# Adding turned states into PSUM with accumulating transposes instead of matmuls with the identity

## The edit

`add_turned` marks its matmuls with the identity as transposes (`is_transpose=True`), still accumulating into `y_ps`. Operands, order and buffers stay.

```diff
@@ add_turned @@
                         last = nc.tensor.matmul(y_ps[:, half, 128 * j:128 * j + 128],
                                                 hct[:, (NT * km + ti) % TURN_SLOTS, j, 128 * half:128 * half + 128],
-                                                ident[:], start=False, stop=False, skip_group_check=True)
+                                                ident[:], is_transpose=True, start=False, stop=False,
+                                                skip_group_check=True)
                 last.then_inc(y_mm, 1)
```

```diff
-    bc_dram = nc.dram_tensor("bc_dram", (2, 2 * S, CH), F32, kind="Internal").ap()
+    bc_dram = nc.dram_tensor("bc_dram", (NCH, 2 * S, CH), F32, kind="Internal").ap()
...
+                nc.scalar.preload_act_table_set("silu_and_others")
                 silu_x(km + 1, 0)
                 silu_x(km + 1, 1)
                 copy_dtx(km)
                 silu_z(km + 1, 0)
                 silu_z(km + 1, 1)
+                nc.scalar.preload_act_table_set("exp_and_others")
                 decay(km, 4, 1)
...
+                nc.scalar.preload_act_table_set("softplus")
                 softplus(km + 1)
+                nc.scalar.preload_act_table_set("exp_and_others")
```

More of the change, by code:

```diff
@@ L455 @@
 Y_ORDER = [1, 2, 3, 0, 5, 4, 6, 7, 8, 9, 11, 12, 10, 14, 15, 13]
+DA, PB, XB, ZB = 2, 2, 2, 2
+INNER_BANK, GATED_BANK, DT_BANK, TURN_BANK = (1, 0), (1, 0), (0, 1), (1, 0)
+X_BANK, TBC_BANK, OUT_BANK = 1, 1, 1
 HC = 4
@@ L509, in phase_b @@
         un = sb("un", [K2, 2, CH])
-        xc = sb("xc", [128, 2, 2, CH])
-        zs = sb("zs", [128, 2, 2, CH])
+        xc = sb("xc", [128, XB, 2, CH])
+        zs = sb("zs", [128, ZB, 2, CH])
         low_bc = sb("low_bc", [64, CH])
@@ L526, in phase_b @@
         mark = sb("mark", [C, 1])
-        d_a = ps("d_a", [128, 2, CH])
+        d_a = ps("d_a", [128, DA, CH])
         dtx_ps = ps("dtx_ps", [128, 2, CH])
         y_ps = ps("y_ps", [128, 2, CH])
-        p_ps = ps("p_ps", [128, 2, CH])
+        p_ps = ps("p_ps", [128, PB, CH])
         sems = {}
@@ L597, in load_b @@
                 after(sp, "dbxv_done", products_through(ON_DVE, at - BSLOTS))
-                sp.dma_start(b_all[:, at % BSLOTS], bc_dram[km % 2, CG * g:CG * g + CG].partition_broadcast(128)
+                sp.dma_start(b_all[:, at % BSLOTS], bc_dram[km, CG * g:CG * g + CG].partition_broadcast(128)
                              ).then_inc(b_in[at % BSLOTS], 16)
@@ L607, in load_c @@
                 sp.dma_start(c_all[:, at % CSLOTS, 0:wide],
-                             bc_dram[km % 2, S + CW * g:S + CW * g + wide].partition_broadcast(128)
+                             bc_dram[km, S + CW * g:S + CW * g + wide].partition_broadcast(128)
                              ).then_inc(c_in[at % CSLOTS], 16)
@@ L614, in store_bc @@
                 after(sp, "rows_done", km + 1)
-                sp.dma_start(bc_dram[km % 2], low_bc[32:64]).then_inc(bc_stored, 16)
+                sp.dma_start(bc_dram[km], low_bc[32:64]).then_inc(bc_stored, 16)
                 after(sp, "bc_stored", 16 * (km + 1))
@@ L709, in make_dtx @@
                 after(pool, "dtx_copied", km - 1)
-                nc.gpsimd.tensor_tensor(dtx[:, km % 2], dt[:, km % 2], xc[:, km % 2], ALU.mult).then_inc(dtx_done, 1)
+                nc.gpsimd.tensor_tensor(dtx[:, km % 2], dt[:, km % 2], xc[:, km % XB], ALU.mult).then_inc(dtx_done, 1)
             for km in range(-1, NCH):
@@ L753, in silu_x @@
                     return
[L754 to L757, removed]
+                after(act, "skip_mm", km - XB + 1)
+                after(act, "dtx_done", km - XB + 1)
                 after(act, f"xh_mm{half}", km + 1)
-                nc.scalar.activation(xc[:, km % 2, half], p_ps[:, 1 - half], ACT.Silu, bias=conv_b[:, half:half + 1]
+                nc.scalar.activation(xc[:, km % XB, half], p_ps[:, INNER_BANK[half]], ACT.Silu, bias=conv_b[:, half:half + 1]
                                      ).then_inc(xh_silu[half], 1)
@@ L764, in silu_z @@
                     return
-                after(act, "gate_done", km - 1)
+                after(act, "gate_done", km - ZB + 1)
                 after(act, f"z_mm{half}", km + 1)
-                nc.scalar.activation(zs[:, km % 2, half], p_ps[:, 1 - half], ACT.Silu).then_inc(z_silu[half], 1)
-                if half == 1:
-                    nc.scalar.preload_act_table_set("exp_and_others")
+                nc.scalar.activation(zs[:, km % ZB, half], p_ps[:, GATED_BANK[half]], ACT.Silu).then_inc(z_silu[half], 1)
             def low(km):
@@ L775, in low @@
                 after(act, "dt_mm1", km)
-                nc.scalar.activation(low_bc[0:32], p_ps[0:32, 1], ACT.Identity, bias=one_row[:]).then_inc(low_done, 1)
+                nc.scalar.activation(low_bc[0:32], p_ps[0:32, X_BANK], ACT.Identity, bias=one_row[:]).then_inc(low_done, 1)
             def rows(km):
@@ L782, in rows @@
                 after(act, "bc_stored", 16 * km)
-                nc.scalar.activation(low_bc[32:64], p_ps[32:64, 1], ACT.Copy).then_inc(rows_done, 1)
+                nc.scalar.activation(low_bc[32:64], p_ps[32:64, X_BANK], ACT.Copy).then_inc(rows_done, 1)
             def copy_bct(km):
@@ L788, in copy_bct @@
                 after(act, "bct_mm", km + 1)
-                nc.scalar.activation(c_t[:, km % 2], p_ps[:, 1, 0:SUB * 2 * S].rearrange("t (j n) -> t j n", j=SUB)[:, :, S + WS:],
+                nc.scalar.activation(c_t[:, km % 2], p_ps[:, TBC_BANK, 0:SUB * 2 * S].rearrange("t (j n) -> t j n", j=SUB)[:, :, S + WS:],
                                      ACT.Copy).then_inc(bct_done, 1)
@@ L794, in softplus @@
                     return
-                nc.scalar.preload_act_table_set("softplus")
                 after(act, "a_done", 2 * S * (km - 1))
@@ L799, in softplus @@
                     after(act, f"dt_mm{half}", km + 1)
-                nc.scalar.activation(dt[:, km % 2], p_ps[:], ACT.Softplus).then_inc(dt_done, 1)
-                nc.scalar.preload_act_table_set("exp_and_others")
+                nc.scalar.activation(dt[:, km % 2], p_ps[:, DT_BANK[0]:DT_BANK[0] + 2], ACT.Softplus).then_inc(dt_done, 1)
             def copy_dtx(km):
@@ L814, in decay @@
                     after(act, "dt_done", km + 1)
-                after(act, "scan", 2 * S * km + 2 * n + half - 1)
-                nc.scalar.activation(d_a[:, half], dt[:, km % 2, half], ACT.Exp,
+                run = 2 * S * km + 2 * n + half
+                after(act, "scan", run - DA + 1)
+                nc.scalar.activation(d_a[:, run % DA], dt[:, km % 2, half], ACT.Exp,
                                      scale=a_neg[:, half, n:n + 1]).then_inc(a_done, 1)
@@ L831, in weigh_turned @@
                 for j in (0, 1):
-                    last = nc.scalar.activation(hct[:, run % TURN_SLOTS, 2 * i + j], p_ps[:, 1 - i, 256 * j:256 * j + 256],
+                    last = nc.scalar.activation(hct[:, run % TURN_SLOTS, 2 * i + j], p_ps[:, TURN_BANK[i], 256 * j:256 * j + 256],
                                                 ACT.Identity, scale=c_t[:, km % 2, 2 * i + j, ti:ti + 1])
@@ L841, in copy_out @@
                 after(act, "bn_done", km)
-                nc.scalar.activation(o_sb[:], p_ps[:, 1], ACT.Copy).then_inc(o_copied, 1)
+                nc.scalar.activation(o_sb[:], p_ps[:, OUT_BANK], ACT.Copy).then_inc(o_copied, 1)
             after(act, "consts", 4)
@@ L918, in inner @@
                 after(pe, f"un_in{p}", 32 * (km // 2 + 1))
-                nc.tensor.matmul(p_ps[:, 1 - half], w_xz[:, 128 * half:128 * half + 128], un[:, p],
+                nc.tensor.matmul(p_ps[:, INNER_BANK[half]], w_xz[:, 128 * half:128 * half + 128], un[:, p],
                                  start=True, stop=True).then_inc(xh_mm[half], 1)
@@ L926, in gated @@
                     after(pe, name, runs)
-                nc.tensor.matmul(p_ps[:, 1 - half], w_xz[:, DI + 128 * half:DI + 128 * half + 128], un[:, km % 2],
+                nc.tensor.matmul(p_ps[:, GATED_BANK[half]], w_xz[:, DI + 128 * half:DI + 128 * half + 128], un[:, km % 2],
                                  start=True, stop=True).then_inc(z_mm[half], 1)
@@ L937, in project_x @@
                 for half in range(2):
-                    last = nc.tensor.matmul(p_ps[0:64, 1], w_x[:, half], xc[:, km % 2, half], start=(half == 0),
+                    last = nc.tensor.matmul(p_ps[0:64, X_BANK], w_x[:, half], xc[:, km % XB, half], start=(half == 0),
                                             stop=(half == 1))
@@ L947, in turn_bc @@
                 for j in range(SUB):
-                    last = nc.tensor.transpose(p_ps[:, 1, 2 * S * j:2 * S * j + 2 * S],
+                    last = nc.tensor.transpose(p_ps[:, TBC_BANK, 2 * S * j:2 * S * j + 2 * S],
                                                low_bc[32:64, 128 * j:128 * j + 128], ident[32:64, 32:64])
@@ L957, in project_dt @@
                 after(pe, "low_done", km + 1)
```

(15 more changed lines are left out.)

## The program it belongs to

```python
xh, z = jnp.split(x @ W_in, 2, axis=-1)
xh = silu(causal_conv_k2(xh, conv_w, conv_b))
x_dbl = xh @ W_x                      # dt_low, B, C
dt = softplus(dt_low @ W_dt + b_dt)
A = -exp(A_log)
def step(h, inp):                     # over the tokens
    dt_t, B_t, C_t, x_t = inp
    dA = exp(dt_t[..., None] * A)
    dBx = dt_t[..., None] * B_t[:, None, :] * x_t[..., None]
    h = dA * h + dBx
    y = einsum('bdn,bn->bd', h, C_t)  # sum over the 16 states
    return h, y
y = scan(step) + xh * D
out = (y * silu(z)) @ W_out
```

## Baseline

| | |
|---|---|
| time, median of 3 runs | 2018.1 us (2017.36 to 2019.51) |
| profiled execution, own time | 2017.59 us |
| its span (slowest core) | 2015.8 us |
| PE busy | 1849.8 us, 92% |
| PEld (weight loads, overlap PE) | 1126.7 us, 56% |
| DVE busy | 1554.7 us, 77% |
| ACT busy | 1508.2 us, 75% |
| POOL busy | 1504.3 us, 75% |
| L1001 PE, `y_ps<-ident,hct`, x4096 | 501.3 us busy, 276 ns mean |
| L976 PE, `y_ps<-hc,ident`, x1024 | 487.9 us busy, 599 ns mean |
| L989 PE, `p_ps<-ident,h`, x2048 | 289.0 us busy, 274 ns mean |
| mean granted TensorE clock | 0.965 |

### Profiler output for the unedited kernel

The page is one execution under the profiler, slowest core; times in us unless marked ns, Lnnn a source line. Parts: engine busy times, 40 slices in busy tenths (PEclk is TensorE's granted clock), DMA queues, the critical chain, the costliest instruction groups (busy, mean ns, idle before and its releaser), DMA issues. The chain is left out here.

```text
span 2015.8 us, 30758 instructions; the slowest of 8 cores (2007.6 to 2015.8 us)
## 1 busy us (share of the span) xinstructions
PE 1849.8 (92%) x10279; PEld 1126.7 (56%) x10279; DVE 1554.7 (77%) x1525; ACT 1508.2 (75%) x2671; POOL 1504.3 (75%) x663
## 2 busy tenths in 40 slices
PE   6999993599999999999999999999999999999806
PEld 2444341266666666666666666666666666666502
DVE  1112122699999999999999999999999999999704
ACT  1223232699999999999999999998999999999503
POOL 2000000799999999999999999999999999999700
PEclk9999996699999999999999999999999999999957
DMA  7000011534444444444444444443444444444137
GB/s 188 5 5 5 4 25 33 170 129 134 144 152 147 135 134 136 145 152 139 134 135 144 139 149 144 145 134 134 134 135 152 146 145 135 134 137 145 45 99 255
DMA packets 56385, 246.85 MB, mean 122 GB/s; under 512 B 7814, under 2 KB 12821, under 8 KB 36774
## 3 DMA queue, kind: packets, MB, share of 16 engines
q1 hardware_dynamic: 53012, 235.32, 36.9%
q10 hardware_dynamic: 3218, 9.57, 1.3%
HBM read 223.72 MB, written 21.15 MB: 121 GB/s over the span
## 5 line engine op out<-in xcount | busy, mean ns | idle before, releaser
L686 POOL TENSOR_TENSOR dbx_p<-dtx,b_all 128x1024 f32<-128x1024 f32 x352 | 828.4, 2362 | 48.0 <-DVE h L1112 46.0
L1112 DVE TENSOR_TENSOR_SCAN h<-d_a,h,dbx_p 128x512 f32<-128x512 f32 x682 | 827.2, 1264 | 1.7 <-issue 0.4
L816 ACT ACTIVATE d_a<-dt,a_neg 128x512 f32<-128x512 f32 x1024 | 706.9, 695 | 143.3 <-DVE h L1112 141.8
L700 POOL TENSOR_TENSOR hc<-h,c_all 128x1024 f32<-128x1024 f32 x256 | 602.5, 2360 | 9.5 <-DVE h L1112 6.7
L1001 PE MATMUL y_ps<-ident,hct 128*128 128x128 f32 x4096 | 501.3, 276 | 10.7 <-ACT hct L832 10.7
L976 PE MATMUL y_ps<-hc,ident 128*128 128x512 f32 x1024 | 487.9, 599 | 0.0
L1001 PEld LDWEIGHTS y_ps<-ident,hct 128*128 128x128 f32 x4096 | 477.3, 192 | 15.7 <-issue 15.7
L832 ACT ACTIVATE hct<-p_ps,c_t 128x256 f32<-128x256 f32 x1024 | 419.0, 472 | 2.3 <-PE p_ps L989 2.3
L1112 DVE TENSOR_TENSOR_SCAN h<-d_a,h,dbx_v 128x512 f32<-128x512 f32 x310 | 379.0, 1264 | 24.0 <-ACT d_a L816 23.9
L989 PEld LDWEIGHTS p_ps<-ident,h 128*128 128x128 f32 x2048 | 238.9, 141 | 116.7 <-issue 76.5
L989 PE MATMUL p_ps<-ident,h 128*128 128x128 f32 x2048 | 289.0, 274 | 5.0 <-ACT hct L832 3.5
(11 more groups left out here) (128 smaller groups left out, 1349.1 us busy)
## 6 DMA issues: line engine op xcount, KB each, us to landing
b_all<-bc_dram SPq DMA_DIRECT2D x128, 1024.0 KB, 5.8
c_all<-bc_dram SPq DMA_DIRECT2D x128, 512.0 KB, 7.8
image<-in_x SPq DMA_DIRECT2D x4, 2048.0 KB, 18.6
o_dram<-o_sb SPq DMA_DIRECT2D x32, 256.0 KB, 7.6
h<-o_dram SPq DMA_DIRECT2D x8, 1024.0 KB, 11.5
out<-r_t ACTq DMA_DIRECT2D x8, 1024.0 KB, 6.6
un<-un_dram SPq DMA_DIRECT2D x64, 34.0 KB
bc_dram<-low_bc SPq DMA_DIRECT2D x32, 64.0 KB, 1.6
```

The costliest lines, as they stand in the source:

```text
L686: nc.gpsimd.tensor_tensor(dbx_p[:, i % POOL_SLOTS], dtx[:, km % 2], b_all[:, at % BSLOTS, n % CG].unsqueeze(1).broadcast_to([128, 2, CH]), ...
L700: nc.gpsimd.tensor_tensor(hc[:, run % HC], h[:, n], c_all[:, at % CSLOTS, i % CW].unsqueeze(1).broadcast_to([128, 2, CH]), ALU.mult).then_ ...
L816: nc.scalar.activation(d_a[:, half], dt[:, km % 2, half], ACT.Exp, scale=a_neg[:, half, n:n + 1]).then_inc(a_done, 1)
L1112: nc.vector.tensor_tensor_scan(h[:, n, half], d_a[:, half], dbx, zero_col[:] if km == 0 else h[:, n, half, CH - 1:CH], ALU.mult, ALU.add). ...
```

## On the chip

The kernel now needs 0.67% more time.

The changed kernel took 2031.2 us (median; 2030.5 to 2033.4) against 2018.0 us for the kernel before. Now and then an execution of any of these kernels, one of six of the changed one, runs slow on one die or both at a lower granted clock; ratios, intervals and ranges of times here leave those out. The ratio is 1.0067, with a 95% interval of 1.0055 to 1.0079. The prediction was 2017 us, in a range of 2004 to 2021 us.

What follows compares the result with a forecast made beforehand. The prediction took VectorE's and ScalarE's loop, 48 us a chunk, to set the pace, though TensorE looked like the limit. Only about 1 us at the phase's end counted: 2018.1 - 1 = 2017 us, range 2004 to 2021 us.

Steps and rivals of the forecast that it cites:

- the work that is saved: Second phase, adding turned states: 8 records instead of 16, 0.9 us less per state, 7.3 us a chunk, 235 us total.
- the saving is off the critical path: Behind each chunk's gate: VectorE's waits for ScalarE's dtx copy and decays grow by as much, so the loop keeps 48 us.
- 1.04 us x 32 = 33 us: At each chunk's gate: it could start up to 0.9 us sooner, at most 33 us over the 32 chunks.
- the end of the phase: After the second phase's last chunk: 1 to 2 us gained once, from the last two added states.
- with TensorE idle in the freed time: In each second-phase chunk: TensorE falls to about 40 of 48 us busy, while the loop's time stays 48 us.
- the strongest way to a slower time: Turned-state stretch: transposes hold the clock less well, chunk 60 us instead of 48, kernel about 2400 us; chance of slower 0.11.
- The rest of the diff: Past the last chunk: ScalarE's reworked table loads may give back a part of the 1 to 2 us gained.

## Review

### Why the prediction was wrong

**Right: the work that is saved.** It was read from the trace before that an ordinary fp32 matmul shows as two records and a transpose as one, and that each of the eight turned states would save 0.9 us of TensorE. After the change the operation has 2048 records instead of 4096, and its own busy time is 235.0 us shorter, the 235 us that were forecast. TensorE as a whole is busy 170 us less, and 41.3 of a chunk's 47.9 us where 40 of 48 was forecast; how the rest of the difference is made up was not worked out.

**Right: the saving is off the critical path.** The argument was that the loop of VectorE and ScalarE sets the pace although TensorE looked 99% busy, and that a sooner gate only lengthens VectorE's next waits for ScalarE. Chunks in which the clock holds take 47.9 us before and after. The gate no longer waits 1.1 us, and the wait for the copy of dtx behind it grew from 6.6 to 27.9 us over 1300 us. The bound on what the gate could give back, "1.04 us x 32 = 33 us", does not follow from its own terms: 0.9 us a chunk would be 29 us, and the wait is 28.1 / 26 = 1.08 us a chunk, 35 us. It did not enter the sum. Of the 1 us that the sum took off for the end of the phase, about half came: the last three gates span 90.2 us instead of 90.7 on the slowest core of each.

**Wrong: "with TensorE idle in the freed time", counted as free.** This is the step that failed: the sum put the idle time at nothing and had no term for the clock. The freed time turned into waits of TensorE for ScalarE, among them 1.33 us (0.33 before) ahead of the last turned state and 0.92 us (none before) ahead of matmuls with the input `un`, which use only 49 of 128 rows. Around that place the granted clock now falls from 2.4 to 1.2 GHz, 2 to 4 times on each core, for 13.7 us each time. One fall lengthens two chunks by about 5.3 us together, since gate, silu and projections all hang on TensorE there. Three of them on the slowest core are 15.7 us, and the kernel became 13.2 us slower. These falls are the main cause, and the runs show it. With the last turned state alone added by ordinary matmuls again, or with the first wait filled by eight transposes of zeros, these falls vanish and the kernel is back within 0.1% of its old time. With the transposes kept and the 49-row operands widened to 128 rows with zeros, they vanish too, and it takes 2012 us.

**Named, but with the wrong cause and the wrong size.** A fall of the clock was given as the strongest way to a slower time, at 2400 us and a chance of 0.11. It was thought to come from transposes that hold the clock less well, in every chunk, in the stretch of the turned states. With ordinary matmuls in place of the transposes, half as many so that the idle times stay the same, there were just as many falls, 25 against 25 on eight cores, and 1.0085 of the old time. The falls come 2 to 4 times in 32 chunks, at one place behind that stretch. As a term of the sum they would be 2 to 4 times 5.3 us, 11 to 21 us on a core, and not some 380 us.

The Trainium skill says in "TensorE: Matmul & The Clock Gate", Part 4: PE-mode transpose, that transposes do not count as busy for the clock gate in the way that matmuls do. For fp32 transposes beside fp32 matmuls this case does not bear that out: there were 25 falls with either kind, and 21 and 20 short ones (3.4 us) when the wait was filled with eight transposes or four matmuls of zeros.

**The rest of the diff**, the table loads above all, was given a part of the microsecond at the end. With the transpose flag alone taken out, the kernel stands at 1.000 (0.9988 to 1.0011) of its old time.

### What to carry to other kernels

Taking work from an engine that is nearly always busy but sets no pace gains nothing, and on TensorE it can cost: look at what fills the freed time, and treat a new wait beside matmuls with few rows as a place where the clock may fall. When a change leaves the busy times of the other engines alone but lengthens the span, compare the granted clock by slices before and after, and then the time of the loop's chunks one by one; a cost that sits in a few of 32 chunks hardly shows in means. If the clock falls, widening a narrow operand with zeros is worth trying: in this kernel it cost no matmul time and kept the clock up, where filler matmuls cured it only in part.

### What the runs showed of the hardware that was not expected

- The rows of a matmul's operands have a part in keeping the clock. With 49 of 128 partitions in use for the matmuls with `un` and waits of 1.33 and 0.92 us around them there were 25 falls on eight cores; with 128 partitions, 79 of them zero, and waits of 1.33 and 1.31 us, none before the last two chunks. The added rows need hold nothing but zeros for it. Whether the rows of the stationary or of the moving operand matter was not tried apart.
- The clock can fall with no long wait near: TensorE was busy all through the 2 us ahead of a fall, and its waits in that chunk were 1.41 us and shorter. With 49 rows and a first wait of 0.33 us, and no second one, as in the kernel before, it did not fall.
- In the kernel with these operands on 128 partitions the start is shorter too: the first gate starts at 417 to 421 us on the eight cores, against 423 to 428 us before. That is most of the 0.35% by which this kernel is faster than the one before, whose 47.9 us a chunk it shares. The second phase's first matmuls, those with `un`, start at 338 to 341 us (not 390) at 1.2 GHz, and the granted clock rises at 341.5 to 345.0 us on the eight cores, against 348.0 to 350.3 us before; the second set of them took 3.03 us instead of 3.61 us.
- Before the last two chunks falls come in two lengths, 13.7 us at one place of the chunk and, with the first wait filled, 3.4 us at another. In the last two chunks of the changed kernel two cores also have a fall of 3.4 us at the first place, 45.3 and 45.4 us after a gate. Why the lengths differ stays open.
